# Packed register codes for TensorE's addresses, a place pitch of 128 in PSUM, swapped count masks and an equality mask in PSUM

### What is the reference?

```python
def _L0_gnn_ref(h, weight, norm, src, dst, rel_type):
    n_nodes = h.shape[0]
    transformed = jnp.einsum('nd,rdo->nro', h, weight)
    msg = transformed[src, rel_type] * norm
    agg = jax.ops.segment_sum(msg, dst, num_segments=n_nodes)
    return jax.nn.relu(agg)
def _L1_gnn_ref(H, Xe, id_Xe, M_W, M_b, U_W, U_b):
    features = H[id_Xe[0]]
    M_in = jnp.concatenate([features, Xe], axis=1)
    Y = jax.nn.relu(M_in @ M_W.T + M_b)
    Z = jax.ops.segment_sum(Y, id_Xe[1], num_segments=H.shape[0])
    U_in = jnp.concatenate([H, Z], axis=1)
    H_next = jax.nn.relu(U_in @ U_W.T + U_b)
    return H_next
def _L2_gnn_ref(feat, weight, src, dst, etypes):
    num_rels = weight.shape[0]
    h_src = feat[src]
    msg = jnp.zeros((h_src.shape[0], weight.shape[2]), dtype=feat.dtype)
    for r in range(num_rels):
        mask = etypes == r
        msg = msg + h_src * mask[:, None].astype(feat.dtype) @ weight[r]
    out = jax.ops.segment_sum(msg, dst, num_segments=feat.shape[0])
    return out
def _L3_gnn_ref(x, edge_index, edge_attr, eps, We, be, W1, b1, W2, b2, gamma, beta):
    LN_EPS = 1e-05
    i, j = (edge_index[0], edge_index[1])
    msg = x[j] + (edge_attr @ We + be)
    agg = jax.ops.segment_sum(msg, i, num_segments=x.shape[0])
    h = (1.0 + eps) * x + agg
    out = jax.nn.relu(h @ W1 + b1) @ W2 + b2
    mu = jnp.mean(out, axis=-1, keepdims=True)
    var = jnp.var(out, axis=-1, keepdims=True)
    return (out - mu) * jax.lax.rsqrt(var + LN_EPS) * gamma + beta
edge_index = jnp.stack([src, dst])
h = jnp.maximum(_layernorm(x, axis=-1), 0.0)
x = x + _L0_gnn_ref(h, L0_gnn_weight, edge_weight1, src, dst, edge_type_16)
h = jnp.maximum(_layernorm(x, axis=-1), 0.0)
x = x + _L1_gnn_ref(h, edge_attr_64, edge_index, L1_gnn_M_W, L1_gnn_M_b, L1_gnn_U_W, L1_gnn_U_b)
h = jnp.maximum(_layernorm(x, axis=-1), 0.0)
x = x + _L2_gnn_ref(h, L2_gnn_weight, src, dst, edge_type_16)
h = jnp.maximum(_layernorm(x, axis=-1), 0.0)
x = x + _L3_gnn_ref(h, edge_index, edge_attr_16, L3_gnn_eps, L3_gnn_We, L3_gnn_be, L3_gnn_W1, L3_gnn_b1, L3_gnn_W2, L3_gnn_b2, L3_gnn_gamma, L3_gnn_beta)
return x
```

### What was edited?

- Rows stage: VectorE packs the eight addresses of a group into one integer, a first block in 6 bits and seven steps of one bit. TensorE loads that integer alone, and gets each address by shift, mask, multiply and add.
- Sums by source: the table of a batch holds two packed integers in place of 32 row offsets and places. Each of the 15 steps has two bits, one for the row and one for the place. TensorE loads both integers once a batch and adds up row and place as it goes. A place is at a pitch of 128 PSUM words in place of 81 with six to a bank; a PSUM set has 16 places (eviction 128x1296 in place of 128x1458), and two sets fill PSUM.
- Counts: the two masks of each matmul change sides, so that the one of 50 columns is the weight load and the one of 98 moves. The small matmul behind takes its difference from a constant.
- Record stage: the mask `earlier` of L706 is a float32 tile in PSUM in place of bfloat16 in SBUF, and a PSUM tile of the table product moves to make room for it.

```diff
@@ -81,10 +81,9 @@
 BATCHES = -(-VISITS // (VB * VSET * 2)) * VSET * 2
 VCOLS = 64
 VTAB = P * VCOLS
-PLACES = 6
 SETS = 2
-SPAN = 3 * PLACES
-TROW = 2 * VB + 2
+SPAN = VB
+TROW = 4
 AROW = (NB + SPAN) * MW
 assert NB == 2 * SEG and BATCHES * VB <= VTAB and NS % LASTS == 0 and HCHS % 2 == 0
 
...
@@ -306,21 +305,21 @@
         @block.tensor
         def _(pe):
             pe.wait_ge(s_tab, 4)
-            nc.tensor.matmul(sweep, zeros[:, 0:NB], zeros[:, 0:NS + 1], start=True, stop=False, skip_group_check=True)
+            nc.tensor.matmul(sweep, zeros[:, 0:NS + 1], zeros[:, 0:NB], start=True, stop=False, skip_group_check=True)
 
             def sums(i, k):
                 pe.wait_ge(s_hot, 2 * i + k + 1)
                 pe.wait_ge(s_sign, 2 * i + k + 1)
                 for t in range(HCH):
-                    final_sum = nc.tensor.matmul(sweep, ms[k][:, :, t], md[k][:, :, t], start=False, stop=False, skip_group_check=True)
+                    final_sum = nc.tensor.matmul(sweep, md[k][:, :, t], ms[k][:, :, t], start=False, stop=False, skip_group_check=True)
                 final_sum.then_inc(s_chunk, 1)
 
             def step(i):
                 sums(i, 0)
                 sums(i, 1)
             peeled(pe, HCHS // 2, step)
-            pe.wait_ge(s_turn, 1)
-            nc.tensor.matmul(square, turned[0:NB, :], ident[0:NB, 0:NB], start=True, stop=True).then_inc(s_square, 1)
+            pe.wait_ge(s_swept, 1)
+            nc.tensor.matmul(square, steps[0:NS + 1, :], swept[0:NS + 1, :], start=True, stop=True).then_inc(s_square, 1)
             pe.wait_ge(s_diag, 1)
             nc.tensor.matmul(tot, ones[0:NS, :], diag[0:NS, :], start=True, stop=True).then_inc(s_tot, 1)
             for j, (c, w) in enumerate(TC):
...
@@ -376,6 +375,10 @@
             link(v.tensor_tensor(fold, ident[:, 0:D], ident[:, D:P], ALU.add))
             link(v.tensor_scalar(tri, iotaf, pidx, None, ALU.is_gt))
 
+            link(v.tensor_copy(steps[0:NS + 1, 0:DS], ident[0:NS + 1, 0:DS]))
+            link(v.tensor_tensor(steps[0:NS + 1, DS:NS], ident[0:NS + 1, DS:NS], ident[0:NS + 1, DS + 1:NS + 1], ALU.subtract))
+            link(v.tensor_scalar(steps[0:NS + 1, DS:NS], steps[0:NS + 1, DS:NS], 0.5, None, ALU.mult))
+
             dve.wait_ge(s_act, 5)
             dve.wait_ge(s_line, 32)
             v.memset(diag, 0.0).then_inc(s_tab, 1)
...
@@ -395,11 +398,7 @@
             peeled(dve, HCHS // 2, step)
 
             dve.wait_ge(s_chunk, HCHS)
-            v.tensor_copy(swept[0:NB, :], sweep).then_inc(s_swept, 1)
-            dve.wait_ge(s_swept, 1)
-            link(v.tensor_copy(turned[0:NB, 0:DS], swept[0:NB, 0:DS]))
-            link(v.tensor_tensor(turned[0:NB, DS:NS], swept[0:NB, DS:NS], swept[0:NB, DS + 1:NS + 1], ALU.subtract))
-            v.tensor_scalar(turned[0:NB, DS:NS], turned[0:NB, DS:NS], 0.5, None, ALU.mult).then_inc(s_turn, 1)
+            v.tensor_copy(swept[0:NS + 1, :], sweep).then_inc(s_swept, 1)
             dve.wait_ge(s_square, 1)
             link(v.tensor_copy(counts[0:NS, :], square))
             link(v.tensor_reduce(total[0:NS, :], counts[0:NS, :], AX.X, ALU.add))
...
@@ -448,7 +447,7 @@
     w0, tb, hb, ht = b.take(R * D), b.take(R * D), b.take(D), b.take(P)
     s_x, s_w0, s_v, s_sum, s_std, s_hb, s_ht, s_hc, s_tm, s_ta, s_tv, s_out = (
         sem("t0_" + n) for n in ("x", "w", "v", "sum", "std", "hb", "t", "tc", "mm", "ca", "cv", "out"))
-    ps_h, ps_w = psum[0:D, 2560:2560 + P], psum[:, 3072:3072 + R * D]
+    ps_h, ps_w = psum[0:D, 3072:3072 + P], psum[:, 3072:3072 + R * D]
     half = R * D // 2
     whole = N // P
     x3 = x.rearrange("p (b f) -> p b f", f=D)
...
@@ -467,7 +466,7 @@
     pick = private.take(CG * NB)
     junk = [private.take(3 * P // 2, BF16) for _ in range(3)]
     posf, before = b.take(SG * CG), b.take(SG * CG)
-    earlier = b.take(3 * P // 2, BF16)
+    earlier = psum[:, 2560:2560 + 3 * P]
     addr, lane, low = (b.take(SG * CG, I32) for _ in range(3))
     assert b.at <= ARENA - NB * D
     s_ld = [sem(f"s_ld{g}") for g in range(SG)]
...
@@ -580,11 +579,11 @@
                     if g == 0 and block:
                         pe.wait_ge(s_hb, i)
                         wait_earlier(pe, s_hc, i - 1)
+                        wait_earlier(pe, s_ta, i - 1)
+                        wait_earlier(pe, s_tv, i - 1)
                         nc.tensor.matmul(ps_h, hb, ident, start=True, stop=True).then_inc(s_ht, 1)
                     if g == 2 and block:
                         pe.wait_ge(s_hc, i)
-                        wait_earlier(pe, s_ta, i - 1)
-                        wait_earlier(pe, s_tv, i - 1)
                         for k in range(2):
                             last = nc.tensor.matmul(ps_w[:, k * half:(k + 1) * half], ht[0:D, :], w0[0:D, k * half:(k + 1) * half],
                                                     start=True, stop=True)
...
@@ -770,7 +769,8 @@
             link(v.tensor_copy(iota3[:, 0:NB], iotaf[:, 0:NB]))
             link(v.tensor_scalar(iota3[:, NB:KW3], iotaf[:, 0:SEG], float(DKEY), None, ALU.add))
             link(v.tensor_scalar(npid, pidx, -1.0, None, ALU.mult))
-            link(v.memset(earlier[:, 0:2 * P], 1.0))
+            for k in range(2):
+                link(v.tensor_scalar(earlier[:, k * P:(k + 1) * P], iotaf, 0.0, 1.0, ALU.mult, ALU.add))
             link(v.tensor_scalar(earlier[:, 2 * P:3 * P], iotaf, pidx, None, ALU.is_lt))
             v.memset(wx2, 0.0).then_inc(s_z, 1)
             for g in range(SG):
...
@@ -1532,6 +1534,11 @@
                 dve.wait_ge(s_v, chain[0])
 
             v.memset(zeros, 0.0).then_inc(s_zero, 1)
+            v.memset(off, 0.0)
+            v.memset(over, 0.0)
+            link(v.memset(digits, 0.0))
+            for j in range(VB - 1):
+                link(v.memset(group(digits)[:, :, j:j + 1], float(4 ** (j % LOW))))
             link(v.tensor_scalar(tri, iotaf, pidx, None, ALU.is_gt))
             row = slice(0, NS)
             link(v.tensor_copy(ftii[row, :], starts[row, :]))
...
@@ -1581,16 +1588,15 @@
             link(v.tensor_scalar(blocki, blocki, 7, None, ALU.arith_shift_right))
             link(v.tensor_copy(cell, blocki))
 
-            first = lambda t: group(t)[:, :, 0:1].to_broadcast([P, TPB, VB])
-            link(v.tensor_tensor(rowv[:, :, 0:VB], group(tile), first(tile), ALU.subtract))
-            link(v.tensor_scalar(rowv[:, :, 0:VB], rowv[:, :, 0:VB], float(ROW), None, ALU.mult))
-            link(v.tensor_tensor(group(off), group(cell), first(cell), ALU.subtract))
-            link(v.tensor_scalar(rowv[:, :, VB:2 * VB], group(off), float(MW), None, ALU.mult))
-            for k in range(1, 3):
-                link(v.tensor_scalar(over, off, float(k * PLACES), float(512 - PLACES * MW), ALU.is_ge, ALU.mult))
-                link(v.tensor_tensor(rowv[:, :, VB:2 * VB], rowv[:, :, VB:2 * VB], group(over), ALU.add))
-            link(v.tensor_scalar(rowv[:, :, 2 * VB:2 * VB + 1], group(tile)[:, :, 0:1], float(ROW), None, ALU.mult))
-            link(v.tensor_scalar(rowv[:, :, 2 * VB + 1:TROW], group(sourc)[:, :, 0:1], float(MW), None, ALU.mult))
+            steps = VB - 1
+            link(v.tensor_tensor(group(off)[:, :, 0:steps], group(cell)[:, :, 1:VB], group(cell)[:, :, 0:steps], ALU.subtract))
+            link(v.tensor_tensor(group(over)[:, :, 0:steps], group(tile)[:, :, 1:VB], group(tile)[:, :, 0:steps], ALU.subtract))
+            link(v.scalar_tensor_tensor(off, off, 2.0, over, ALU.mult, ALU.add))
+            link(v.tensor_tensor(off, off, digits, ALU.mult))
+            link(v.tensor_reduce(rowv[:, :, 0], group(off)[:, :, 0:LOW], AX.X, ALU.add))
+            link(v.tensor_reduce(rowv[:, :, 1], group(off)[:, :, LOW:steps], AX.X, ALU.add))
+            link(v.tensor_scalar(rowv[:, :, 2:3], group(tile)[:, :, 0:1], float(ROW), None, ALU.mult))
+            link(v.tensor_scalar(rowv[:, :, 3:4], group(sourc)[:, :, 0:1], float(MW), None, ALU.mult))
             v.tensor_copy(out, rows).then_inc(s_out, 1)
 
             link(v.tensor_scalar(over, vnum, whole, 4.0 * NPAD, ALU.is_ge, ALU.mult))
...
@@ -1675,6 +1683,22 @@
         @block.vector
         def _(dve):
             v = nc.vector
+            chain = [0]
+
+            def link(ins):
+                chain[0] += 1
+                ins.then_inc(s_v, 1)
+                dve.wait_ge(s_v, chain[0])
+
+            of_tile = lambda t: t[0:1, :].rearrange("p (g j) -> p g j", j=G)
+            unit = 1.0 / (WIDEN * D)
+            for j in range(G):
+                v.memset(weight[0:1, j:j + 1], unit * (1 if j == 0 else 1 << (j + 5)))
+            v.tensor_copy(of_tile(rise)[:, :, 0:1], of_tile(blkd)[:, :, 0:1])
+            link(v.tensor_tensor(of_tile(rise)[:, :, 1:G], of_tile(blkd)[:, :, 1:G], of_tile(blkd)[:, :, 0:G - 1], ALU.subtract))
+            link(v.tensor_tensor(of_tile(rise), of_tile(rise), weight[0:1, :].rearrange("p (o j) -> p o j", o=1).to_broadcast([1, GROUPS, G]), ALU.mult))
```

(78 more changed lines are left out.)

### What did one profiled run look like?

One profiled execution on the slowest core, in us unless ns is written; L12 is line 12 of the kernel. 1 busy time (PEld: TensorE's weight loads), 2 busy tenths in 40 slices (PEclk: granted clock), 3 DMA queues, 4 the chain that ended last, 5 costly groups with the idle time before them and its releaser, 6 DMA issues. The chain is left out here.

```text
span 28236.8 us, 295582 instructions
## 1 busy us (share of the span) xinstructions
PE 15212.5 (54%) x59536; PEld 8585.4 (30%) x59537; DVE 13721.8 (49%) x34866; ACT 4848.0 (17%) x14303; POOL 13063.2 (46%) x13181
## 2 busy tenths in 40 slices
PE   8555555455555655555655555555444444444444
PEld 8333333222222322222322222344233333333333
DVE  4766666555555566666555555544222222222223
ACT  2444444322222111111100000122100000000001
POOL 0777777777777577777477777211100000000000
PEclk9555555577777677777777777655555555555555
DMA  0444444322222122222322222466211111111111
GB/s 29 131 129 130 130 130 124 95 64 64 62 64 64 50 63 63 61 63 63 109 61 63 63 61 63 149 232 232 79 63 62 62 63 62 63 62 62 63 62 52
DMA packets 1056469, 2376.18 MB, mean 84 GB/s; under 512 B 314201, under 2 KB 440927, under 8 KB 1042223
## 3 DMA queue, kind: packets, MB, share of 16 engines
q1 hardware_dynamic: 601950, 1707.08, 18.8%
q0 software_dynamic: 440272, 656.48, 8.7%
q10 hardware_dynamic: 13568, 3.72, 0.1%
HBM read 1907.09 MB, written 459.10 MB: 84 GB/s over the span
## 5 line engine op out<-in xcount | busy, mean ns | idle before, releaser
L1420 PE MATMUL psum<-arena 128*128 128x512 f32 x9528 | 6679.8, 864 | 5273.6 <-DMA arena<-table,arena 1816.5
L1291 POOL DMA_INDIRECT arena<-table,arena x6352 | 5996.4, 944 | 2270.6 <-issue 1932.8
L1335 DVE TENSOR_TENSOR arena<-arena,psum 64x256 f32 x9528 | 3987.8, 419 | 4605.6 <-PE psum L1420 2603.8
L1905 PE MATMUL psum<-arena 128*128 x23808 | 3745.6, 244 | 4335.2 <-issue 3970.3
L1420 PEld LDWEIGHTS psum<-arena 128*128 128x128 f32 x9528 | 2553.2, 282 | 9335.1 <-issue 7081.3
L805 POOL DMA_INDIRECT rec<-arena x3125 | 3722.1, 1191 | 1048.3 <-issue 951.6
L1905 PEld LDWEIGHTS psum<-arena 128*128 128x128 bf16 x23808 | 2476.1, 104 | 5604.9 <-issue 4536.9
L1965 POOL TENSOR_TENSOR arena<-arena 128x896 f32<-128x896 f32 x7 | 19.5, 2816 | 8087.7 <-DMA arena<-in_unit 8087.7
L1846 DVE TENSOR_TENSOR arena<-arena,psum 128x1458 f32 x496 | 830.4, 1674 | 5889.3 <-PE psum L1905 5889.3
L1291 POOL DMA_INDIRECT arena<-ptable,arena x3176 | 2998.2, 944 | 1145.9 <-issue 967.3
L1309 DVE TENSOR_TENSOR arena<-psum,arena 128x2048 f32<-128x2048 f32 x1191 | 2728.8, 2292 | 37.0
(11 more groups left out here) (309 smaller groups left out, 14655.1 us busy)
## 6 DMA issues: line engine op xcount, KB each, us to landing
arena<-gathered SPq DMA_DIRECT2D x496, 976.0 KB
arena<-rec SPq DMA_DIRECT2D x297, 1408.0 KB
arena<-keyline SPq DMA_DIRECT2D x625, 320.0 KB, 3.4
gathered<-arena POOLq DMA_DIRECT2D x397, 488.0 KB, 2.8
arena<-in_edge SPq DMA_DIRECT2D x625, 232.0 KB
arena<-rec SPq DMA_DIRECT2D x400, 352.0 KB, 8.1
arena<-table,arena POOLq DMA_INDIRECT x6352, 2.4
arena<-lanes SPq DMA_DIRECT2D x99, 1024.0 KB
```

Source lines behind the costliest of these rows:

```text
L1291: nc.gpsimd.indirect_dma_start(rows[q][:, j * D:(j + 1) * D], None, tab, bass.IndirectOffsetOnAxis(ap=idx[:, j, field:field + 1], axis=0)) ...
L1335: v.tensor_tensor(block_sum, block_sum, ps[j // 2][half, j % 2 * LANES:(j % 2 + 1) * LANES], ALU.add).then_inc(s_add[j], 1)
L1420: last = nc.tensor.matmul(ps[u], rows[q][:, 2 * u * D:(2 * u + 2) * D], hot[q % HB][:, u * PAIR:(u + 1) * PAIR], start=True, stop=True)
L1905: last = nc.tensor.matmul(sets[t % SETS][:, bass.ds(to, MW)], hots[t % HR][:, j * P:(j + 1) * P], windows[t % WR][:, bass.ds(row + k * MW, ...
```

### How fast was the old version?

| | before |
|---|---|
| median of 3 runs | 28239.27 us (28226.89 to 28251.16) |
| the profiled execution's own time | 28238.51 us |
| its span | 28236.8 us |
| TensorE matmuls busy | 15212.5 us, 54% |
| VectorE busy | 13721.8 us, 49% |
| GpSimd busy | 13063.2 us, 46% |
| ScalarE busy | 4848.0 us, 17% |
| counts, matmuls of L315 | 60 to 646 us; granted clock 0.97 of full |
| record stage, scatters of L805 | 728 to 5419 us; 0.50 in 1500 to 5000 us |
| rows stage, matmuls of L1751 | 17951 to 19867 us; 0.59 in 18100 to 19900 us |
| sums by source, matmuls of L1905 | 20063 to 28119 us; 0.50 in 20200 to 28100 us |

### Did it help?

The edit cost 0.98% of the run time.

The kernel after takes 28520.57 us (median of 4, 28519.59 to 28525.64), the kernel before 28245.22 us beside it (28226.89 to 28259.04). The ratio is 1.0098, with a 95% interval of 1.0081 to 1.0116: 275 us slower, where 23,850 us was forecast.

The account below looks back on a forecast made before the run. Four stages bound differently: register loads ahead of TensorE's matmuls (sums by source, rows), GpSimd's scatters (record), matmul columns (counts). Savings of 3,220, 560, 400 and 50 sum to 4,230 us, giving 24,010, shaded to 23,850 us; range 22,700 to 24,700.

Parts of the forecast that it names:

- the gaps ahead of the matmuls were register loads: Sums by source: the 3.99 us wait before each half batch is the load of 16 registers, about 0.25 us each.
- What the unpacking costs: Sums by source: some five fused operations of 46 ns a visit, partly hidden beside matmuls, counted as 1 us a batch.
- The term: Sums by source: loads save about 7.5 us, unpacking costs 1 us; 6.5 us over 496 batches, 3,220 us less.
- Rows stage: TensorE idles 1.86 us a group for eight loads; seven go, unpacking comes: 1.4 us x 397 groups, 560 us less.
- Record stage: GpSimd's scatters set the pace and VectorE's two-SBUF-operand operations block them; with the mask in PSUM, 400 us less.
- the 725 us above the median: Record stage: scatter mean 1191 over median 959 ns, 232 ns x 3125, taken as blocking by VectorE's two-SBUF-operand operations.
- Counts: Counts stage, a matmul every 187 ns: swapping the masks' sides was taken to save 50 us.
- the forecast's two readings: Counts: columns cost alike on both sides, swap does nothing; or the 98-column weight load rules, up to 200 us less.
- The faster clock: TensorE, no longer resting every 4 us, may get its faster clock; forecast shaded from 24,010 to 23,850 us.
- The way to a slower kernel: Sums by source: unpacking over 1.1 us a visit, batch 16.3 to 18.8 us, time 28,500 us; chance of slower 0.02.

### Why was the prediction wrong?

The main cause, outright: in the stage of the sums by source, TensorE's queue works off register instructions and matmuls one after the other, and the unpacking put some 690 ns of them into each of 15 visits of a batch, 10.3 us, where the loads that it saved cost 7.4 us a batch and the other address operations got 1.55 us cheaper. A batch (16 visits) went from 16.2 to 17.6 us (8055.7 and 8729.4 us over 496), 674 us in all. With the register loads alone put back, at the new pitch, the kernel took 27849.2 us in place of 28520.6.

- **That the gaps ahead of the matmuls were register loads: right.** The forecast took 0.25 us a register from an idle time of 3.99 us between half batches. The loads stand in the trace before at 1.93 us for eight registers, and their successor starts 1.99 us after their start; two loads make the gap. After, a load of two registers takes 0.53 us. From two to eight registers the duration grows by 1.40 us, or 0.23 us a register. The Trainium skill, page "DMA: Bandwidth & Descriptors", section "Latency and other measured facts", gives a load into registers a floor of about 600 ns; the trace goes below it, with 533 ns for two registers and 302 ns at the median for the one register that a group of the rows stage loads, and the measurement decides.
- **What the unpacking costs: this step failed, and it turned the sign.** The forecast counted 1 us a batch, from five fused operations of 46 ns a visit and the belief that matmuls of 0.17 us each would hide part of them. Measured were 10.3 us. Both halves were wrong. First the size: the fused operations of the unpacking take 117 and 170 ns, not 46, and each instruction's successor starts about 60 ns after its end (an operation of 36 ns is followed after 97). Five instructions thus cost 691 ns a visit. By durations alone they are 36 + 36 + 117 + 32 + 170 = 391 ns. Second the hiding: 24 matmuls in 4.12 us was not the array's speed but the queue's, which already carried address operations (95 ns to the next) between the matmuls. With 14 of the 15 unpackings and most of the matmuls' own address operations gone, matmuls followed one another after 75 ns at the granted clock of 0.50 (45 in 3.37 us), and after 42 ns at 1.00 (43 in 1.81 us). So three matmuls are some 0.2 us of array work at the clock that the stage had, too little to hide 0.69 us behind, and nothing was hidden: the starts in the queue add up to the whole visit of 1.08 us. The term was forecast at 3,220 us less and was 674 us more.
- **Rows stage: the same error.** It was forecast to give 560 us and cost 123. The forecast took the unpacking of a group's eight addresses for about 0.2 us (seven eighths of the 1.86 us of idle time, less the 1.4 us that it counted). Each of seven unpacking steps takes two instructions, whose successors start 93 and 195 ns later, so 2.0 us a group, and the loads saved were 1.6 us (the next instruction starts 2.00 us after a load of eight registers, 0.36 us after one of a single register). With the eight loads put back alone, the kernel took 28414.5 us in place of 28520.6, and the stage 1915 us in place of 2039. The profile puts much of the idle time ahead of a group down to VectorE's one-hot matrices, but undoing TensorE's register work alone removed the loss.
- **Record stage: right in mechanism, too small in size.** The forecast said that VectorE's mask operation, with two SBUF operands, blocked GpSimd's scatters, which pace the stage, and counted 400 us. The stage gave 549. The scatter's median didn't move (959 and 962 ns), but its mean fell from 1191 to 1016 ns, 175 ns x 3125 = 547 us. With the mask alone put back into SBUF, the mean was 1192 ns and the time 29081.5 us. The trace shows where the long scatters lie: before, 1093 of the 3125 took over 1050 ns, and all but two of them overlapped the mask operation (of the shorter ones, 19% did). After, 370 are left, and all but two overlap another VectorE operation with both operands in SBUF, which the change left alone (911 ns, 625 times). So, as far as overlap shows, the forecast's reading of the 725 us above the median as such blocking was right, and the mis-sized step is the share of the mask operation, 400 us for 547. The Trainium skill, page "SBUF — State Buffer", section "SBUF: two separate sides", says that VectorE and GpSimd share a pair of ports under an exclusive lock, and that a VectorE operation with two SBUF inputs takes it against a GpSimd operation that reads SBUF. The trace agrees: 1192 ns with both inputs in SBUF, 1016 with one in PSUM. The lock itself is not seen in a trace.
- **Counts: nothing, where 50 us was forecast.** The swap made the weight load shorter (285 to 173 ns at the median) and the stage stayed at 585.4 and 585.5 us, 187 ns a matmul. That fits the first of the forecast's two readings, by which the 148 columns cost alike on either side; no run tells it from another limit that both orders share. The granted clock was 1.00 from 60 to 646 us in both kernels; the 0.97 in the table of the kernel before is that of 0 to 706 us.
- **The faster clock: didn't come.** The time was shaded by 160 us for it. TensorE's matmul records were busy 46% of the stage before and after, and the granted clock stayed at 0.50, the 1.2 GHz level. It rose (0.82 on the mean) where the register work was gone and they were busy 64% (1158.9 of 1800 us). The faster clock would not have shortened the unpacking: in the rows stage, where both levels occur, the instruction behind a fused operation of 137 ns starts 195 ns after it at a granted clock of 0.50 and of 1.00 alike.
- **The way to a slower kernel** was named in the forecast: unpacking of over 1.1 us a visit, a batch of 18.8 us, and 28,500 us in all. The direction and the mechanism were right, and the agreement with the measured 28,520.6 us is luck. That way was priced at 2.5 us more a batch, 1,240 us, and measured 674; it set against this gains of 1,010 us elsewhere, and these came to 426 (549 less the rows stage's 123). The two errors cancel. A chance of 0.02 was too low. The 46 ns were those of one kind of operation, and the trace of the kernel before already held fused ones of 84 ns (the next instruction up to 143 ns later) and of 173 ns (231 ns later) in the same queue.
- **Left over:** 25 us in the gather stages, which the change doesn't touch, and 2 us between the stages' sum and the medians' difference. The gathers there take 945 ns before and 947 after at the median, 9528 x 2 = 19 us of the 25. The kernel with one step unpacked has the same gather stages as the kernel after and spent 12391.2 us in them (944 ns), as long as the kernel before, so the gather stages' code is not the cause; what is stays open.

The change thus holds one part that gains (the mask in PSUM), two that are neutral (the pitch, the swap) and two that lose (the two packings). With the loads back in the sums by source alone, the kernel is 1.5% faster than before (ratio 0.985, 0.9834 to 0.9867).

### What carries over to other kernels?

Where an engine's work is many short instructions, look at its queue before its busy share. Here register arithmetic between the matmuls was paid in full: its distances from start to start added up to the whole visit, and they were about 60 ns longer than the durations shown. So price an instruction by the distance to the next start in the trace of before, for each kind of operation by itself, and set the sum against the loads that it replaces. Here one more loaded register cost 0.23 us, so the two values of a visit 0.47 us, and computing them 0.69 us. A VectorE operation that can have one operand in PSUM is worth moving where GpSimd's transfers set the pace: here this gave 549 us.

### What did the runs show of the hardware that was not expected?

- Without register work between them, pairs of a weight load and a matmul of 81 moving columns follow one another after 42 ns at a granted clock of 1.00 (43 in 1.81 us) and after 75 ns at 0.50 (45 in 3.37 us). With one address operation for each, at 0.50, it is 124 ns (95 + 29).
- The distance from a register instruction to the next start did not depend on TensorE's granted clock: 195 ns behind a fused operation of 137 ns, at 0.50 and at 1.00.
- An `a + ((code >> n) & 1) * c` into a register of TensorE's queue was built as one or two plain operations and one fused one, of 112 to 175 ns in the sums by source. The fused operations that compute a matmul's address take 42 to 56 ns in the same stage, so one price for all is wrong. What stands between the end of a register instruction and the next start is about 60 ns ahead of another register instruction, and 28 to 49 ns ahead of a weight load.
- A load into TensorE's registers took 302 ns for one, 533 for two and 1935 for eight, at the median.
- With 14 of 15 unpackings and most address operations left out, and the clock at 0.82 in that stage, the launch took 21879.6 us in place of 28520.6. That kernel sums other rows, so the time is no goal; it shows how much of the stage was register work, which no busy share counts.
